# Three pair buffers, a later index transpose, and near and state products behind the gate product

**Trace summary.** One profiled execution on the slowest core, in us unless ns is written; L12 is line 12 of the kernel. 1 busy time (PEld: TensorE's weight loads), 2 busy tenths in 40 slices (PEclk: granted clock), 3 DMA queues, 4 the chain that ended last, 5 costly groups with the idle time before them and its releaser, 6 DMA issues. The chain is left out here.

```text
span 1913.4 us, 38597 instructions
## 1 busy us (share of the span) xinstructions
PE 1657.8 (87%) x15178; PEld 1284.4 (67%) x15178; DVE 1333.6 (70%) x3507; ACT 786.9 (41%) x1486; POOL 766.2 (40%) x598
## 2 busy tenths in 40 slices
PE   3876777668998899899998999989988999799887
PEld 2544666557776677677776777667767777566676
DVE  3778787896688777966687668866796567654332
ACT  0221343433443344434443444344444445255464
POOL 0100322125442464335432554246533553365364
PEclk9988888889999999999999999999999999899999
DMA  9975588648876798768874887589876875356575
GB/s 130 199 151 96 84 194 201 138 139 170 172 172 150 147 195 171 165 112 181 178 173 100 182 182 174 141 158 188 183 150 129 175 160 158 97 166 176 146 235 148
DMA packets 215469, 304.64 MB, mean 159 GB/s; under 512 B 60642, under 2 KB 189882, under 8 KB 196858
## 3 DMA queue, kind: packets, MB, share of 16 engines
q1 hardware_dynamic: 139186, 123.86, 37.7%
q10 hardware_dynamic: 20552, 135.65, 21.2%
q0 software_dynamic: 55552, 42.68, 14.1%
HBM read 242.52 MB, written 59.41 MB: 158 GB/s over the span
## 5 line engine op out<-in xcount | busy, mean ns | idle before, releaser
L902 PE MATMUL pf<-xin,wr 128*128 128x324 f16 (+1 forms) x3456 | 486.3, 289 | 66.4 <-ACT h1f L1041 61.2
L1574 POOL DMA_INDIRECT out_dram<-y,slout x200 | 354.9, 1775 | 414.9 <-ACT y L1069 266.8
L924 PE MATMUL pf<-h,wr 128*128 128x324 f16 (+1 forms) x3456 | 464.5, 292 | 0.0
L902 PEld LDWEIGHTS pf<-xin,wr 128*128 128x128 f16 x3456 | 311.7, 98 | 197.9 <-issue 58.4
L924 PEld LDWEIGHTS pf<-h,wr 128*128 128x128 f16 x3456 | 320.4, 100 | 112.7 <-issue 0.3
L1559 POOL DMA_INDIRECT xg<-x_split,idx x256 | 276.7, 1081 | 259.1 <-DVE idx L1390 170.9
L1041 ACT ACTIVATE h1f<-pf,wsc 128x324 f32<-128x324 f32 (+1 forms) x576 | 277.1, 497 | 236.0 <-PE pf L902 174.7
L1418 DVE SCALAR_TENSOR_TENSOR h<-h1f,wsc,h 128x648 f16<-128x648 f32 (+1 forms) x288 | 250.3, 879 | 150.6 <-ACT h L1049 148.0
L1058 ACT COPY yT<-pf 128x324 f32<-128x324 f32 (+1 forms) x144 | 56.9, 398 | 367.5 <-PE pf L924 367.5
L661 PE MATMUL pa<-we,xt 128*98 128x256 f32 x768 | 176.2, 387 | 0.0
L1049 ACT ACTIVATE h<-h1f,wsc 128x648 f16<-128x648 f32 (+1 forms) x216 | 167.4, 775 | 7.0
(11 more groups left out here) (165 smaller groups left out, 2159.0 us busy)
## 6 DMA issues: line engine op xcount, KB each, us to landing
wr<-w_split ACTq DMA_DIRECT2D x128, 1024.0 KB, 6.6
xt<-in_x_dram SPq DMA_DIRECT2D x160, 196.0 KB
xt<-in_x_dram SPq DMA_DIRECT2D x96, 189.0 KB
w_split<-wr SPq DMA_DIRECT2D x16, 1024.0 KB, 5.0
raw<-in_L_ffn_w_dram SPq DMA_DIRECT2D x24, 512.0 KB, 8.6
xe<-in_x_dram SPq DMA_DIRECT2D x32, 196.0 KB
out_dram<-h SPq DMA_DIRECT2D x32, 196.0 KB
x_split<-xhl SPq DMA_DIRECT2D x32, 196.0 KB
```

Source lines behind the costliest of these rows:

```text
L902: last = pe.matmul(pf[:, m % 2, 0:n], wr[:, e % 2, 0, wp, o:o + P], xin[:, e % 2, hf, xp, 0:n], start=k == 0, stop=k == 5)
L924: last = pe.matmul(pf[:, 2 + dh, 0:n], wr[:, e % 2, 1, wp, o:o + P], hidden(e)[:, hp, f, :], start=k == 0, stop=k == 3 * FO - 1)
L1574: pool.indirect_dma_start(out=out_rows, out_offset=bass.IndirectOffsetOnAxis(ap=slout[0:n, g % 2, e % NE, c:c + 1], axis=0), in_=y[0:n, e ...
```

**Starting point.**

| what | value |
|---|---|
| time, median of 3 runs | 1924.41 us (1916.7 to 1926.34) |
| profiled execution: its time, its span | 1916.5 us, 1913.4 us |
| TensorE busy | 1657.8 us, 87% |
| VectorE busy | 1333.6 us, 70% |
| ScalarE busy | 786.9 us, 41% |
| GpSimd busy | 766.2 us, 40% |
| TensorE busy in 838 to 1031 us (193 us) | 182.54 us, VectorE 142.56 us |
| TensorE busy in 250 to 450 us (200 us) | 140.06 us, VectorE 167.70 us |
| TensorE idle ahead of the first expert product | 66.4 us, of which 61.2 us are waits for gelu |

**Computes.**

```python
h = concat([patches @ W_embed + b + pos, txt], axis=1)          # 32 x 324 x 256
x = layernorm(h)
q, k, v = x_head @ Wq, x_head @ Wk, x_head @ Wv                  # 8 heads of 32
ret = ((q @ k.T) * decay_causal) @ v
ret = (ret - mean) * rsqrt(var + 1e-5) * gn_w + gn_b             # per head
g = x @ W1
h = h + (g * sigmoid(g) + ret) @ W2
x = layernorm(h)
probs = softmax(x @ gate_w.T)                                    # 8 experts
gain, pick = top_k(probs.T, 81)                                  # per expert and image
y = gelu(x[pick] @ w1[e]) @ w2[e]                                # 256 -> 1024 -> 256
out = h; out[pick] += gain * y
```

**Modification.** The pair buffer `h1f` gets three pairs instead of two; room for it comes from laying `rT` over `kT`. The index transpose of most groups goes from ahead of step 9 to behind step 10 and into another bank. The near product (gate logits of the first norm) goes from step 12 to step 4, ahead of the state product, which now writes bank 2 instead of bank 0 and no longer waits for `s2`. VectorE takes both ahead of `norm2`, which goes from behind step 3 to behind step 4.

```diff
+NH = 3
...
-        if s == 1 and calm(g - 1):
-            put(0, ("index", g - 1))
         put(GAP[9], ("attn", i, 9))
         if more:
             put(0, ("norm1", i + 1))
         put(GAP[10], ("attn", i, 10), i, 10)
+        if s == 1 and calm(g - 1):
+            put(0, ("index", g - 1))
...
             put(GAP[3], ("attn", i + 1, 3))
-        put(0, ("norm2", i), i, "norm2")
+        choose(i, "norm2")
         if more:
-            put(GAP[4], ("attn", i + 1, 4), i, 4)
-        elif g:
+            put(GAP[4], ("attn", i + 1, 4))
+        put(0, ("norm2", i))
+        if more or g:
             choose(i, 4)
         put(GAP[11], ("attn", i, 11))
...
-        rT = sb("rT", [P, DH, S])
+        rT = kT
...
-        h1f = sb("h1f", [P, 2, 2, SL])
+        h1f = sb("h1f", [P, NH, 2, SL])
...
                 def state(i):
                     pe.wait_ge(c_kt, i + 1)
-                    pe.wait_ge(c_s2, i + 1)
+                    if i:
+                        pe.wait_ge(c_far, i)
...
-                            last = pe.matmul(pa[:, 0, o:o + P], kt[0:HP, c, P * hf:P * (hf + 1)],
+                            last = pe.matmul(pa[:, 2, o:o + P], kt[0:HP, c, P * hf:P * (hf + 1)],
...
                         turn(xh, pa, 0).then_inc(M_XT, 1)
...
                     elif p == 4:
+                        route_near(i)
                         state(i)
-                        if i == 0:
-                            route_near(0)
                     elif p == 5:
                         pe.wait_ge(c_state, 2 * i + 1)
+                        pe.wait_ge(c_s2, i + 1)
                         pe.wait_ge(c_near, i + 1)
...
-                    elif p == 12 and i + 1 < B:
-                        route_near(i + 1)
...
                     if calm(g):
-                        pe.wait_ge(c_rn, 2 * FIRST[g + 1] + 4)
+                        pe.wait_ge(c_rT, FIRST[g + 1] + 2)
...
                     act.wait_ge(m_1, m + 1)
-                    if m >= 4:
-                        act.wait_ge(c_hl, m // 2 - 1)
+                    if m >= 2 * NH:
+                        act.wait_ge(c_hl, m // 2 - NH + 1)
...
                     elif p == 4:
+                        take_near(i)
                         dve.wait_ge(M_ST, i + 1)
...
-                    elif p == 12 and i + 1 < B:
-                        take_near(i + 1)
```

More of the change, by code:

```diff
@@ L489, in build, with bank_of @@
         turned = pf[:, 0:2, 0:G * PAD].bitcast(F16).rearrange("p b (k s n) -> p b k s n", k=2, s=G)
+        def bank_of(g):
+            return 1 if calm(g) else 3
         def taken(e, hf):
@@ L818, in attention @@
                         pe.wait_ge(c_xh, i + 1)
+                        if i and GROUP[i - 1][1] == 1 and calm(GROUP[i - 1][0] - 1):
+                            pe.wait_ge(c_idx, GROUP[i - 1][0])
                         turn(xh, pa, 0).then_inc(M_XT, 1)
@@ L828, in attention @@
                     elif p == 4:
+                        route_near(i)
                         state(i)
-                        if i == 0:
-                            route_near(0)
                     elif p == 5:
                         pe.wait_ge(c_state, 2 * i + 1)
+                        pe.wait_ge(c_s2, i + 1)
                         pe.wait_ge(c_near, i + 1)
+                        g, s = GROUP[i]
+                        if g and s == 1 and not calm(g - 1):
+                            pe.wait_ge(c_idx, g)
                         scores(0, 0)
@@ L863, in turn_index @@
                     if calm(g):
-                        pe.wait_ge(c_rn, 2 * FIRST[g + 1] + 4)
+                        pe.wait_ge(c_rT, FIRST[g + 1] + 2)
+                    elif g + 1 < NG:
+                        pe.wait_ge(c_near, FIRST[g + 1] + 2)
                     else:
-                        pe.wait_ge(c_far, min(FIRST[g + 1] + 1, B))
+                        pe.wait_ge(c_far, B)
                     n = NE * SIZES[g]
-                    pe.transpose(pa[0:CAP, 3, C_IDX:C_IDX + n], pack[0:n, :, 0], ident[0:n, 0:n]).then_inc(m_iT, 1)
+                    pe.transpose(pa[0:CAP, bank_of(g), C_IDX:C_IDX + n], pack[0:n, :, 0], ident[0:n, 0:n]).then_inc(m_iT, 1)
                 def gather(e, hf):
@@ L1038, in first @@
                     act.wait_ge(m_1, m + 1)
-                    if m >= 4:
-                        act.wait_ge(c_hl, m // 2 - 1)
-                    act.activation(h1f[:, m // 2 % 2, m % 2, 0:n], pf[:, m % 2, 0:n], ACT.Gelu, scale=wsc[:, e % NE, 0:1])\
+                    if m >= 2 * NH:
+                        act.wait_ge(c_hl, m // 2 - NH + 1)
+                    act.activation(h1f[:, m // 2 % NH, m % 2, 0:n], pf[:, m % 2, 0:n], ACT.Gelu, scale=wsc[:, e % NE, 0:1])\
                         .then_inc(c_gelu, 1)
@@ L1048, in first @@
                             act.wait_ge(m_2, DH * (e - 1))
-                        act.activation(hidden(e)[:, 0, f - 1:f + 1, :], h1f[:, m // 2 % 2, :, 0:n], ACT.Copy,
+                        act.activation(hidden(e)[:, 0, f - 1:f + 1, :], h1f[:, m // 2 % NH, :, 0:n], ACT.Copy,
                                        scale=wsc[:, e % NE, 1:2]).then_inc(c_hh, 1)
@@ L1238, in attention @@
                     elif p == 4:
+                        take_near(i)
                         dve.wait_ge(M_ST, i + 1)
                         dve.tensor_tensor(sbd[:, :, :, :].rearrange("p h u e -> p (h u) e"),
-                                          pa[:, 0, :].rearrange("p (k e) -> p k e", k=4),
+                                          pa[:, 2, :].rearrange("p (k e) -> p k e", k=4),
                                           bd.unsqueeze(1).broadcast_to([P, 4, P]), ALU.mult).then_inc(c_state, 1)
@@ L1251, in attention @@
                                 .then_inc(c_w2G, 1)
-                            take_near(0)
                     elif p == 5:
@@ L1382, in index @@
                     dve.wait_ge(m_iT, g + 1)
[L1383 to L1386, removed]
                     if g >= 2:
@@ L1389, in index @@
                             dve.wait_ge(d_gath[k], fetched(NE * (g - 2) + NE - 2 + k))
-                    dve.tensor_copy(idx[:, g % 2, 0:n], pa[0:CAP, 3, C_IDX:C_IDX + n]).then_inc(c_idx, 1)
+                    dve.tensor_copy(idx[:, g % 2, 0:n], pa[0:CAP, bank_of(g), C_IDX:C_IDX + n]).then_inc(c_idx, 1)
                 def place(g):
@@ L1409, in split @@
                     q, k, n = (FO * e + f) // 2, f // 2, SIZES[group_of(e)] * CAP
-                    hi, pair = hidden(e)[:, 0, f - 1:f + 1, :], h1f[:, q % 2, :, 0:n]
+                    hi, pair = hidden(e)[:, 0, f - 1:f + 1, :], h1f[:, q % NH, :, 0:n]
                     scale = wsc[:, e % NE, 1:2]
```

**Predicted.** TensorE was taken to bound the kernel, busy 87% of the span, with only its idle time able to change. Gains of 78 us against a price of 55 made about -20 us: likeliest 1906 us, range 1868 to 1946.

**After the run.** Change in run time: +1.1%.

The changed kernel takes 1940.01 us (median of 4 runs, 1937.93 to 1942.88) where the kernel before, beside it, takes 1920.56 us: a ratio of 1.0107, 95% interval 1.0082 to 1.0133. It is slower by about 19 us.

What follows compares the result with a forecast made beforehand.

Steps and rivals of the forecast that it cites:

- gains of 78 us: TensorE waits saved: near product 30 us, chosen indices 18, state product's wait for s2 10, gelu wait 20.
- a price of 55 us: Second norm behind the state product: TensorE stalls some 3.3 us in place of 0.77 in about 22 images, +55 us.
- only TensorE's idle time can change: Whole kernel: TensorE is busy 87% of the span, and what the change can alter is its idle time.
- The third pair buffer: First expert product: ScalarE's gelu runs further ahead of VectorE's splits, -20 us of the 61.2 us wait for gelu.
- The near and state products early: TensorE's wait for the near product's scaling falls by 30 us; the state product no longer waits for s2, -10 us.
- The later index: Wait for the chosen indices, 28.6 us, mostly covered behind the output product: -18 us.
- A term put at nothing: Expert matmuls behind the stall: the prediction counted stall time only and gave no size for slower matmuls.
- The chain itself: Plain image: state product, mask, norm, cast, then gelu at 915.0; TensorE dry from 911.7, a stall of some 3.3 us.
- The strongest way to slower: ScalarE's late cast costs 3 us in nearly every image (+80 us), only 50 us come back: 1954 us; slower 0.29.
- the near wait: In the slower case, TensorE's wait for the near product merely moves to the masks behind it; only 50 us come back.

**Why the prediction was wrong.**

The forecast was about 20 us faster, from gains of 78 us and a price of 55 us; the kernel became 19 us slower. The main cause of the slowdown is the second norm behind the state product. ScalarE takes the norm's result in its program order, and the gelus of the expert blocks stand behind that cast. When the norm comes late, ScalarE waits (110.0 us in all 32 images, 29.1 us before), no gelu empties a PSUM bank, and TensorE, the bounding engine, runs dry for about 3 us in three of every four middle images; the matmuls behind the idle time then often run at the lower clock. Putting the norm back and nothing else took the kernel from 1940.0 to 1888.1 us, below the 1919 us of before; moving ScalarE's cast behind five more expert steps, norm still late, gave 1876.1 us; moving the norm alone into the kernel before made that 43 us slower.

The prediction said that only TensorE's idle time can change. The profiled executions, each with the same 15178 matmuls, show that this is not so (us; idle is the span less the busy time):

| kernel | span | TensorE busy | TensorE idle |
|---|---|---|---|
| before | 1913.4 | 1657.8 | 255.6 |
| before, third pair buffer alone | 1901.1 | 1659.6 | 241.5 |
| changed | 1936.1 | 1675.0 | 261.1 |
| changed, norm put back | 1887.2 | 1654.5 | 232.7 |
| changed, norm and middle indices put back | 1878.0 | 1649.8 | 228.2 |

The change made TensorE idle for 5.5 us more and busy for 17.2 us more, with the same work.

- *The step that failed is the gains, forecast at 78 us.* Built up part by part, medians against each other, they came to 30. The third pair buffer, forecast at 20 us, gives 13 alone: TensorE's wait for gelu fell by 27.6 us, but 17.2 came back at its waits for the indices and for `oT`. The near and state products early, forecast at 40 us (30 and 10), give about 29: the kernel with three pair buffers and these, with norm and middle index transposes in their old places (and the few small edits that go with these), takes 1876.2 us against 1904.8 with the buffers alone. The wait for the near product (41.4 us) is gone there, but the scores wait 20.7 us for the mask on the state, and the first expert product 11.7 us longer for gelu. The later index, forecast to win 18 us, costs about 12 (1888.1 against 1876.2 us, norm in its old place in both). The four differences, -13, -29, +12 and +52, sum to +22, from a kernel before that took 1917.9 us in that round (the result's own difference is 19), because each starts where the one before ends; the sizes could differ in another order.
- *Why the later index has the other sign.* The prediction took 18 us out of a total wait of 28.6 us for the indices, behind the output product. But only six of the nine waits belong to groups whose transpose moves, 13.7 us together before; the other three, 14.8 us, are at the ends and could not be covered by this. Those six did go, but the gather of the first tokens starts from these indices, and nothing was said of what waits for it: in the image looked at the indices are there 17.1 us behind the start of the embedding product, and not 12.8. With norm in its old place the tokens came late by 2.4 to 8.0 us in six groups, 24.5 us, where the kernel with the early index waits 1.3 us once.
- *A term put at nothing is the slower matmuls.* The price of the late norm was forecast at 55 us, all of it idle time, and came to 52; in the table, changed against norm put back, it is 28.4 us of idle time and 20.5 us of longer busy time. That the total fits is luck, two errors that cancel. The chain itself was right, 3.3 us of idle time forecast in a plain image and 3.40 and 2.98 measured; but it was counted for about 22 images and 15 of the middle ones have it (16 waits over 2 us, with one late), and with the late norm other waits are shorter (for the state's mask 3.4 us where the norm put back has 19.1, for gathered tokens 16.2 against 24.5). What was missed is the clock: in one image 12 matmuls behind the stall took 3.18 us in place of 1.82. Ten filler matmuls in each image from the ninth on, in the idle time, which leave the cast as late as it was, took the kernel from 1940.0 to 1916.5 us.
- *The strongest way to slower* named the cast, at 1954 us with the near wait moving on to the masks. The cast was right, the second half was not what happened: the scores wait 12.7 us for the masks, against 41.6 for the near product before.
- *The sum itself.* -78 and +55 are -23 us, which from the 1924.4 us of before gives 1901; the 1906 us called likeliest lies 5 us above its own sum.

The Trainium skill, page "TensorE: Matmul & The Clock Gate", section "HAM oscillation — how this bites in real kernels", tells of a kernel in which waits between bursts of matmuls throttled TensorE again, so that each burst started cold. This trace agrees in part: 0.50 was granted behind 3.39 us with no matmuls, but 5 of 15 such bursts ran at full speed.

What stays open: why the clock fell behind some of these idle times and not behind others, and how much of the time the filler would have brought back had it left no idle time (1.25 us of it stayed in the image looked at).

**What to carry to other kernels.**

An operation moved later on one engine is also moved for every engine that takes its result in program order: look up what stands behind that consumer, here gelu behind a cast, before counting what the move frees. Where a wait of the bounding engine is covered by moving the waiting step, follow that step's result too; here indices that came about four microseconds later in their image made their gather late. Of a total of waits, count only those that the change can reach: here 13.7 of 28.6 us. A stall of a few microseconds on TensorE should be priced with the slower matmuls behind it: here some 20 us beside 28 us of idle time.

**What the runs showed of the hardware.**

Idle times of much the same length had different sequels. In the changed kernel 12 matmuls took 1.82 us behind 2.98 us of idle time at 972.24, 1.82 behind 3.39 at 498.36, 3.18 behind 3.40 at 920.29, and 2.40 behind 3.58 at 1024.44. And a kernel with 230 more matmuls (53.3 us of busy time) ran 24 us faster than the one without them, at a granted clock of 1.00 in place of 0.97 over 463.5 to 1614 us.
